# ScalarE issues the normalized-row stores, and the first gate product moves ahead of the last turns and logits

### Which function is being tuned?

```python
def reference(x, ctx_2048, router_w, router_bias, w_gate, w_up, w_down, sw_gate, sw_up, sw_down):
    x = x + einsum('emk,enk->emn', quant_dequant_rows(_layernorm(x)), quant_dequant_blocks(ctx_2048))
    h = _layernorm(x)
    scores = sigmoid(h @ router_w)                      # groups, then the top 8 of 32
    ...
    shared = (silu(h @ sw_gate) * (h @ sw_up)) @ sw_down
    routed = ...                                        # silu(gate) * up, down, weighted sum over 8 experts
    return x + routed + shared
```

### What does the change do?

The store of a normalized tile goes from SyncE's queue to ScalarE's, one step of the pipeline earlier in the program. The second turn of tile TT-2 goes behind the first gate product, and the logits of TT-2 behind the first up product; on ScalarE the split of the first down weights goes ahead of the copy of those logits. A wait on the stores of `out` is added ahead of ScalarE's loop.

```diff
-            def norm_store(t):
-                sp.wait_ge(s_norm, t + 1)
-                sp.dma_start(tokens[t * P:(t + 1) * P, :], wide(1)).then_inc(s_norm_st, 16)
-
             for s in range(FIRST, LAST):
-                if live(s - 12):
-                    norm_store(s - 12)
                 if live(s + 1):
                     ctx_load(s + 1)
...
+            def norm_store(t):
+                act.wait_ge(s_norm, t + 1)
+                act.dma_start(tokens[t * P:(t + 1) * P, :], wide(1)).then_inc(s_norm_st, 16)
+
...
                     norm(s - 11)
                 if live(s - 6):
                     centred(s - 6)
+                if live(s - 11):
+                    norm_store(s - 11)
...
             def first_tile():
 
-                logits_out(TT - 2)
                 act.wait_ge(s_prod, 2 * TT)
                 split_hi(2, 0)
+                logits_out(TT - 2)
                 for h in range(2):
                     norm_out(TT - 1, h)
                 logits_out(TT - 1)
...
             tile(0, 1, unweighted)
+            act.wait_ge(s_x1_st[1], 16 * (TT // 2))
...
-                if live(s - 12):
+                if live(s - 12) and s < TT + 10:
                     norm_turn(s - 12, 1)
...
             def last_norm():
+                logits(TT - 2)
                 for h in range(2):
                     norm_turn(TT - 1, h)
 
-            tile(0, 0, lambda: logits(TT - 2), last_norm, lambda: logits(TT - 1))
+            tile(0, 0, lambda: norm_turn(TT - 2, 1), last_norm, lambda: logits(TT - 1))
```

### Where does the old version spend its time?

How to read it: one execution, slowest core, us unless ns; L and a number is a source line. 1 busy time by engine, 2 the same in 40 slices (tenths; PEclk the granted TensorE clock), 3 DMA queues, 4 the chain that set the end, 5 groups by cost and what they waited for, 6 DMA issues and landing times.

```text
span 6170.1 us, 98138 instructions
## 1 busy us (share of the span) xinstructions
PE 5998.3 (97%) x26930; PEld 4965.0 (80%) x26933; DVE 4068.3 (66%) x8906; ACT 2018.9 (33%) x3511; POOL 3068.5 (50%) x2744
## 2 busy tenths in 40 slices
PE   4998899999989999999999999999999999999999
PEld 3887788788878888888888888888888888878887
DVE  7885678755556656676666666666676666676564
ACT  6774222222222222232322323233233333243232
POOL 7772000265545555555555555555555555555554
PEclk9999999999999999999999999999999999999999
DMA  3444422433255545575555555655576667687443
GB/s 123 164 154 135 111 64 65 98 67 66 61 103 106 104 67 104 108 145 106 106 105 107 103 108 103 108 104 107 105 146 123 128 118 135 107 155 134 66 64 62
DMA packets 310790, 655.01 MB, mean 106 GB/s; under 512 B 88446, under 2 KB 121216, under 8 KB 310720
## 3 DMA queue, kind: packets, MB, share of 16 engines
q0 software_dynamic: 155296, 322.67, 31.5%
q1 hardware_dynamic: 155424, 331.54, 22.3%
HBM read 441.39 MB, written 210.34 MB: 106 GB/s over the span
## 4 chain that ended last, share of the span: by engine, by line
PE 84%; DMA 7%; POOL 3%; issue 3%; DVE 2%; ACT 1%; SPq 0%; DVEq 0%; POOLq 0%; ACTq 0%
PE bank L1194 28%; PE bank L1195 27%; PE bank L1196 27%; DMA out_dram<-row_out 3%; POOL slots L501 2%; DMA slots<-stage_picks,stage_rows 2%; PE bank L1189 1%; PE bank L1243 1%; DVE w_lo L771 1%; DMA idx_g<-slots 0%; DMA scr<-tokens,idx_q 0%; DMA scr<-tokens 0%; DVE bank L935 0%; DMA tile_sets<-set_i 0%; POOL w_raw L383 0%
## 5 line engine op out<-in xcount | busy, mean ns | idle before, releaser
L1196 PE MATMUL bank<-w_hi,xT_lo 128*128 128x512 f32 x5856 | 2284.9, 390 | 0.0
L1194 PE MATMUL bank<-w_hi,xT_hi 128*128 128x512 f32 x5600 | 2190.2, 391 | 39.8 <-DVE xT_lo L925 36.4
L1195 PE MATMUL bank<-w_lo,xT_hi 128*128 128x512 f32 x5600 | 2184.0, 390 | 0.0
L935 DVE STREAM_TRANSPOSE bank<-silu 32x128 f32<-32x128 f32 x5344 | 1725.5, 323 | 77.7
L433 POOL DMA_INDIRECT scr<-tokens,idx_q x1088 | 1143.6, 1051 | 482.1 <-issue 242.5
L1196 PEld LDWEIGHTS bank<-w_hi,xT_lo 128*128 128x128 f32 x5856 | 1103.1, 188 | 230.9
L1194 PEld LDWEIGHTS bank<-w_hi,xT_hi 128*128 128x128 f32 x5600 | 1055.0, 188 | 265.8 <-issue 47.6
L1195 PEld LDWEIGHTS bank<-w_lo,xT_hi 128*128 128x128 f32 x5600 | 1055.0, 188 | 217.6
L1194 PE MATMUL bank<-w_hi,hT 128*128 128x512 f32 x2928 | 1144.9, 391 | 9.1 <-issue 4.5
L1195 PE MATMUL bank<-w_lo,hT 128*128 128x512 f32 x2928 | 1141.2, 390 | 0.0
L957 DVE TENSOR_TENSOR silu<-bank,silu 128x512 f32<-128x512 f32 x334 | 230.2, 689 | 1348.9 <-PE bank L1196 1257.3
(11 more groups left out here) (196 smaller groups left out, 4151.1 us busy)
## 6 DMA issues: line engine op xcount, KB each, us to landing
w_raw<-in_L_ffn_w_gate_dram SPq DMA_DIRECT2D x128, 512.0 KB, 10.3
w_raw<-in_L_ffn_w_up_dram SPq DMA_DIRECT2D x128, 512.0 KB, 15.3
w_raw<-in_L_ffn_w_down_dram SPq DMA_DIRECT2D x128, 512.0 KB, 8.8
scr<-tokens SPq DMA_DIRECT2D x64, 512.0 KB
out_dram<-row_out POOLq DMA_DIRECT2D x64, 512.0 KB, 14.0
scr<-tokens,idx_q POOLq DMA_INDIRECT x1088, 2.8
scr<-in_x_dram SPq DMA_DIRECT2D x32, 512.0 KB, 6.0
out_dram<-row_out SPq DMA_DIRECT2D x32, 512.0 KB, 8.4
```

Of the source, the lines that this page charges most:

```text
L935: last = v.transpose(bank[5][q * QP:(q + 1) * QP, :].rearrange("p (k r j) -> p k r j", k=IB, r=QB)[:, :, r], silu[r * QP:(r + 1) * QP, q * ...
L1194: pe.matmul(dst, xs[0], ws[0], start=first, stop=False)
L1195: pe.matmul(dst, xs[0], ws[1], start=False, stop=False)
L1196: return pe.matmul(dst, xs[1], ws[0], start=False, stop=last)
```

### How fast was the old version?

| what | before |
|---|---|
| median of three runs | 6173.22 us (6171.49 to 6185.44) |
| profiled execution, time / span | 6171.55 / 6170.1 us |
| TensorE matmul busy | 5998.3 us (97%) |
| ScalarE / VectorE busy | 2018.9 (33%) / 4068.3 us (66%) |
| TensorE busy from 100 to 500 us, each 100 us | 95.87, 97.43, 97.43, 97.31 us |
| TensorE busy from 500 to 600 / 600 to 700 us | 80.50 / 76.62 us |
| ScalarE busy from 200 to 300 us | 77.96 us |
| granted clock from 520 to 540 / 540 to 560 / 620 to 640 us | 0.78 / 0.71 / 0.66 |

### Did it help?

New time over old: 0.9964, so close to no change.

The kernel now takes 6150.59 us (median of six runs, 6147.41 to 6156.68) against 6172.89 us for the kernel before in the same comparison; the ratio is 0.9964, 95% interval 0.9954 to 0.9974. That is 22.3 us less. The profiled executions differ by 19.5 us (span 6170.1 and 6150.6 us).

What follows compares the result with a forecast made beforehand. TensorE sets the pace between 520 and 700 us, stalled three times by transfers. 28 + 3 - 3 - 2 = 26 us saved, or 22 us with the larger give-back; 6148 us likeliest, 8 in 10 between 6132 and 6163.

Steps and rivals of the forecast that it cites:

- the store goes out ahead of the weights and the waits for ScalarE's write vanish: Between 520 and 700 us: stores issued before the weights on their own queue remove TensorE waits of 15.5 and 4.5 us.
- the gate product fills the wait of 8.1 us, and most of that is kept: Near the down weights, the gate product fills most of TensorE's 8.1 us wait for the copy of the first half turned.
- the wait for the rows of tile 2: At expert tile 2, rows behind the second weight set still wait for the last store; TensorE's wait grows 2 to 6 us.
- residual rows behind the weights: Between 520 and 700 us, residual rows still queue behind the weights, giving back an estimated 2 to 3 us.
- The clock, 3 us: Behind the stalls between 520 and 700 us, some 3 us of lowered clock may come back.
- 28 us of stalls: Between 520 and 700 us, TensorE's waits of 15.5, 4.5 and most of 8.1 us go, about 28 us.
- The rival, that ScalarE paces the attention steps: Attention steps: own-write wait and store issue cost ScalarE about 1.2 us in 32 steps, 38 us, giving 6186 us; slower 0.05.

### Why was the prediction right in its sum and wrong in one step?

The forecast was 6148 us, some 25 us saved; 6150.6 us was measured, 22.3 us saved.

**The main cause.** The gain comes from the moved stores of the normalized tiles: on ScalarE's queue, one step earlier in the program, they no longer stand behind weights. With only that half of the change the kernel took 6150.55 us, as with both (6150.59 us); with only the new order of products and turns it took 6174.68 us, beside 6171.57 us before. ScalarE may write a normalized tile only when the last one has been stored. Before, SyncE's queue held 4 MB of gate and up weights ahead of one such store and 2 MB of down weights ahead of another, and ScalarE stood for 18.24 and 9.74 us. Those two stores landed 21.2 and 12.3 us after their issue; now they are issued ahead of the weights, at 511.00 and 589.58 us, and land after 2.6 us each, and neither wait exists. The last store is issued at 617.02 instead of 639.85 us, the second weight set and the rows of expert tile 2 follow it, and the first product of tile 2 begins 20.5 us earlier. This step of the forecast, that the store goes out ahead of the weights and the waits for ScalarE's write vanish, held: they fell from 20.0 us to none.

How much of this is the other queue and how much the earlier place, no run separates. That the queue matters shows at the store behind the one just named: it was issued at 525.45 us, when the DMA engines were full of the same weights (shares of 1.07 and 1.06 in the two stretches of 10 us from 520 us), and landed after 9.7 us, while a store of `out` of the same size, issued 4 us before it on SyncE's queue, took 24.8 us. The Trainium skill, "DMA: Bandwidth & Descriptors", section "Queues, rings and completion order", states that the queues of SyncE and ScalarE have a ring each on the same 16 engines, and that an engine takes packets from its rings in turn. By that rule a store on the other queue takes its turns beside the weights and doesn't stand behind them, and the trace agrees (9.7 us, against 24.8 us).

**The step that failed: the gate product fills the wait of 8.1 us, and most of that is kept.** The forecast counted these 8.1 us as gained and let 2 to 6 us of them come back, as the last store now comes after the gate product. The wait did go (8.1 to 1.0 us), but no gain from it shows. The start of expert tile 2 was set by the last store and the 6 MB of weights loaded behind it, not by how early TensorE had finished tiles 0 and 1: from the first of these loads to the landing of tile 2's rows it takes 38.4 us before and 38.6 us after. The new order even puts the last store behind the gate product: 617.02 us, against 615.89 us with the moved stores alone. So the wait for the rows of tile 2 grew from 6.4 to 14.5 us, by 8.1 us, where the forecast let it grow by 2 to 6 us. Where these rows were loaded ahead of the weights, tile 3 waited 13.45 us instead, and the time stayed (6150.46 us). The forecast also laid the 8.1 us to ScalarE's split of the up weights. That is part of it: the split ended at 631.34 us, and ScalarE then stood for 4.68 us until VectorE had the last tile's statistics, before the copy at 636.23 us.

**Mis-sized: residual rows behind the weights, 2 to 3 us.** The mechanism was right, and the price was 6.3 us in the profile (0.9 to 6.3 us in five profiled kernels with the same weights ahead); with the up weights issued three steps later it was 0.6 us, and the kernel took 6142.91 us, 7.7 us less. Before the change this wait was hidden: ScalarE's own stall put off the loads of these rows to 546.13 us, where they landed within 4 us; now they are issued at 530.33 us, behind the weights, and the second of them takes 17.2 us.

**The clock, 3 us.** The start of tile 2 moved by 20.5 us and TensorE's waits fell by 17.6 us, so about 2.9 us came back as faster work; TensorE's busy time from 480 us to that start fell from 158.75 to 155.78 us. At the lower of the two levels (1.2 GHz) the large matmuls of this stretch follow one another every 0.43 us, and otherwise every 0.23 us. Before, they run at the lower level from 545.65 to about 551.3 us, behind the stall of 15.5 us, from 637.8 to about 640.3 us, behind the wait of 8.1 us, and from 658.7 to about 664 us, behind one of 2.2 us; in the kernel after, from 549.6 to about 553 us, behind the wait of 6.3 us, and from 631 to about 634.5 us, behind one of 2.2 us.

**The sum.** Forecast: 28 us of stalls and 3 us of clock gained, 5 to 9 us given back. Shown by the waits: 27.9 us of stalls gone, 4.0 us more from small waits on the residual sum that the forecast left out, 2.9 us of clock, and 6.3 + 8.0 us given back, which is 20.5 us. The losses were 14.3 us where 5 to 9 us had been forecast, and small waits that had not been counted made up for 4.0 us of that, so that the sum came out this close is in part luck.

**The rival, that ScalarE paces the attention steps once it issues 32 stores and the kernel ends at 6186 us, didn't come about.** Its issue of a store shows as 0.34 us, and TensorE was busy for 97.43 us from 200 to 300 us in both kernels.

### What carries over to other kernels?

A small store whose completion frees a buffer shouldn't share an issuing queue with megabytes of prefetch: here the stores moved to another queue and one step earlier were worth 22 us. Before reordering work to fill a wait, find what starts the next stage: if that is a transfer which some event releases, only an earlier event helps, and the filled wait comes back later. When one stall goes, look for what it hid; here it was the residual rows behind the same weights, worth 7.7 us more.

### What did the runs show of the hardware?

The same 512 KB store took 2.6 us to land ahead of the weights; with 4 MB of weights in flight it took 9.7 us on ScalarE's queue, and a store of that size took 24.8 us on SyncE's, the queue of the weights.

The tail of a prefetch can hold up what is issued long after it. With the second weight set spread between row loads, the last of four up-weight loads of 512 KB took 29.1 us to land, where the quickest took 11.4 us; the rows issued 14 us after it landed only 26.2 us after their own issue. For 8 us of that time SyncE's queue took 5.8% of the DMA engines' time and a store from GpSimd 20.9%, so the engines were far from full; no run shows what held the weights up.

The same work with the same 4 MB ahead of its residual rows waited for them 6.3, 4.5, 4.6, 5.5 or 0.9 us in five profiled kernels that agree up to that point. With the up weights taken out of the way the four runs lay within 2.0 us of one another, with them in it the six runs of the whole change within 9.3 us (6147.41 to 6156.68).
